# Identity matrix loaded first, more filler products at the start, expert gate product two turns earlier

### What is the reference?

```python
xn = layernorm(x)                       # x: (1, 2048, 128)
q, k, v = split(xn @ w_qkv.T)           # 16 heads of 64
q = q*cos + rotate_half(q)*sin + fenc   # the same for k
attn = softmax(q @ k.T * 64**-0.5)
y_attn = (attn @ v) @ w_out.T + b_out
gates, idx = top_k(softmax(xn @ w_router.T), 2)   # 8 experts, capacity 320
hidden = silu(xn @ w_gate.T)                      # 256 wide
y_ffn = sum_e combine[:, e] * (hidden @ w_down[e].T)
out = x + y_attn + y_ffn
```

### What was edited?

The identity is loaded in front of the first chunk of x. The 32 products of constants stay; when the first chunk has landed, 18 more run, and 8 more between its transposes and the first key product. The gate product "hd" moves from turn 57, the second of the last pair, to turn 55, the last of the pair before.

```diff
-WARM = {("xt", 0): 32}
+WARM, WARM_NORMALISED, WARM_LEFT = 32, 18, 8
...
-             ("hd",): 57, ("rank", 2): 57, ("rank", 3): 58, ...
+             ("hd",): 55, ("rank", 2): 57, ("rank", 3): 58, ...
...
+            load(ident[:, :], ident_in, ident_here)
             load_x(0)
-            load(ident[:, :], ident_in, ident_here)
             load(w_raw[:, :], w_in[0], w_here)
...
+            def warm(count):
+                for _ in range(count):
+                    mm(scores_at[:, 1, 0:2 * P], share[:, 0:P], share[:, :])
...
                 if ev == ("xt", 0):
                     pe.wait_ge(consts_set, 1)
-                for _ in range(WARM.get(ev, 0)):
-                    mm(to[:, 0:2 * P], share[:, 0:P], share[:, :])
+                    warm(WARM)
+                    pe.wait_ge(x_here[0], 16)
+                    warm(WARM_NORMALISED)
...
                     if c == 0:                      # event "kk", the key product
                         pe.wait_ge(wl_done, p + 1)
+                    if n == 0:
+                        warm(WARM_LEFT)
                     if p == 0:
                         wait_read(pe, ("xt", c))
```

More of the change, by code:

```diff
@@ L114 @@
 EXPERT_AT = {("gh",): 44, ("gl",): 44, ("lt",): 56, ("rank", 0): 56, ("rank", 1): 56,
-             ("hd",): 57, ("rank", 2): 57, ("rank", 3): 58, ("ct",): 59, ("ex", 0, 0): 60, ("ex", 0, 1): 61, ("ex", 1, 0): 61, ("ex", 1, 1): 61}
+             ("hd",): 55, ("rank", 2): 57, ("rank", 3): 58, ("ct",): 59, ("ex", 0, 0): 60, ("ex", 0, 1): 61, ("ex", 1, 0): 61, ("ex", 1, 1): 61}
 def make_plan():
```

### What does the profiler show before the change?

One profiled execution on the slowest core, in us unless ns is written; L12 is line 12 of the kernel. 1 busy time (PEld: TensorE's weight loads), 2 busy tenths in 40 slices (PEclk: granted clock), 3 DMA queues, 4 the chain that ended last, 5 costly groups with the idle time before them and its releaser, 6 DMA issues.

```text
span 280.8 us, 6304 instructions; the slowest of 8 cores (274.9 to 280.8 us)
## 1 busy us (share of the span) xinstructions
PE 259.4 (92%) x2385; PEld 193.3 (69%) x2385; DVE 212.2 (76%) x417; ACT 140.7 (50%) x268; POOL 175.0 (62%) x118
## 2 busy tenths in 40 slices
PE   8389989999899999999999999999998999799994
PEld 8275547677677767876787678767776776577553
DVE  0768586888887888788878887888788877569471
ACT  2148647565446554645464555455556455545121
POOL 0204503568769975997599759975997677533720
PEclk9659999999999999999999999999999999999998
DMA  6998002611221121112111211121111116000000
GB/s 72 308 252 240 29 1 71 168 26 39 65 59 32 38 69 39 39 38 62 45 33 37 66 45 34 37 65 41 31 37 39 40 41 187 2 0 2 0 4 19
DMA packets 10573, 17.20 MB, mean 61 GB/s; under 512 B 2502, under 2 KB 4264, under 8 KB 10288
## 3 DMA queue, kind: packets, MB, share of 16 engines
q1 hardware_dynamic: 10544, 16.81, 23.9%
HBM read 9.33 MB, written 0.13 MB: 34 GB/s over the span
## 4 chain that ended last, share of the span: by engine, by line
PE 74%; DVE 12%; issue 6%; ACT 3%; DMA 3%; SPq 1%; DVEq 0%; ACTq 0%
PE ring L438 23%; PE scores_at L438 21%; PE oT L438 21%; PE k_bank L438 9%; DVE mparts L937 5%; DMA probs<-in_x 2%; DVE k_bank L917 1%; ACT mwide L742 1%; DVE cos L830 1%; DMA k_turn<-k_sin 1%; DVE probs L814 1%; ACT v L757 1%; SPq L414 1%; DVE mneg L942 0%; DVE k_sin L904 0%
## 5 line engine op out<-in xcount | busy, mean ns | idle before, releaser
L354 POOL TENSOR_TENSOR sums<-sums,probs 128x1024 f32<-128x1024 f32 x45 | 107.2, 2382 | 32.0 <-ACT probs L663 29.4
L937 DVE TENSOR_REDUCE mparts<-ring 128x1 f32<-128x512 f32 x128 | 82.1, 683 | 28.0 <-PE ring L438 27.9
L663 ACT ACTIVATE probs<-scores_at 128x1024 f32<-128x1024 f32 x64 | 66.1, 1033 | 45.1 <-PE scores_at L438 45.1
L438 PE MATMUL oT<-probs,v 128*64 128x256 f32 x512 | 62.5, 385 | 0.0
L438 PEld LDWEIGHTS oT<-probs,v 128*64 128x64 f32 x512 | 33.8, 136 | 21.0 <-issue 6.6
L438 PE MATMUL scores_at<-qh,kh 64*128 64x256 f32 x256 | 42.0, 322 | 2.9 <-issue 1.4
L438 PE MATMUL scores_at<-qh,kl 64*128 64x256 f32 x256 | 36.6, 278 | 0.0
L438 PE MATMUL scores_at<-ql,kh 64*128 64x256 f32 x256 | 36.6, 278 | 0.0
L438 PE MATMUL scores_at<-mq,share 64*128 64x256 f32 x256 | 36.5, 277 | 0.0
L438 PEld LDWEIGHTS scores_at<-qh,kh 64*128 64x128 f32 x256 | 24.5, 184 | 16.9 <-issue 14.3
L723 ACT CAST kh<-k_bank 128x512 fp32r<-128x512 f32 x32 | 19.0, 592 | 25.5 <-DVE k_bank L917 20.9
(11 more groups left out here) (131 smaller groups left out, 436.5 us busy)
## 6 DMA issues: line engine op xcount, KB each, us to landing
k_turn<-k_sin SPq DMA_DIRECT2D x112, 64.0 KB, 2.1
w_raw<-in_w SPq DMA_DIRECT2D x6, 192.0 KB, 2.7
probs<-in_x SPq DMA_DIRECT2D x4, 256.0 KB, 7.5
cos<-in_cos SPq DMA_DIRECT2D x4, 256.0 KB, 10.3
sin<-in_sin SPq DMA_DIRECT2D x4, 256.0 KB, 10.7
swapped<-in_swapped SPq DMA_DIRECT2D x1, 1024.0 KB, 12.9
swapped<-in_wd SPq DMA_DIRECT2D x1, 1024.0 KB, 5.0
probs<-in_four SPq DMA_DIRECT2D x4, 196.0 KB
```

Source lines behind the costliest of these rows:

```text
L354: eng.tensor_tensor(to, to if n > 1 else old, new, ALU.add).then_inc(summed, 1)
L438: return pe.matmul(o, l, r, start=start, stop=stop, skip_group_check=True)
L663: act.activation(probs[:, t % SLOTS, :, :, :].rearrange("p a b c -> p (a b c)"), scores_at[:, :, :].rearrange("p a b -> p (a b)"), ACT.Exp ...
L937: dve.tensor_reduce(mparts[:, OWN_BLOCKS * h + i_q, c:c + 1], to[:, :], AX.X, ALU.max).then_inc(emptied["dve"], 1)
```

### What were the times without the change?

| what | value |
|---|---|
| median of 3 timed runs | 282.71 us (280.92 to 298.5) |
| profiled execution: its own time, its span | 282.6 us, 280.8 us (core 5, the slowest) |
| spans of cores 0 to 7 | 276.4, 274.9, 279.8, 276.8, 277.3, 280.8, 278.6, 280.5 us |
| mean clock of cores 0 to 7 | 0.997, 0.998, 0.978, 0.997, 1.000, 0.979, 0.986, 0.979 |
| PE busy | 259.4 us (92% of the span) |
| chain that ended last, by engine | PE 74%, VectorE 12%, "issue" 6% |
| core 5 from 10 to 20 us | clock 0.50 to 0.52, PE busy 6.9 us |
| core 4 from 8 to 25 us | clock 1.00 |

### Did it help?

Change in run time: +0.78%.

| | before | after |
|---|---|---|
| median of 20 runs | 284.02 us (280.92 to 298.5) | 284.88 us (282.88 to 310.57) |
| ratio, with its 95% interval | | 1.0078 (1.0054 to 1.0102) |
| profiled execution: its own time, its span | 282.6, 280.8 us | 282.88, 281.1 us |
| mean landing of the first chunk of x, eight cores | 5.23 us | 6.39 us |
| latest of the eight landings | 7.47 us | 8.42 us |

The kernel became slower by 0.8%. (The comparison uses undisturbed runs alone; in some executions all cores of a die run at a lower clock.) The early loss of clock is gone, as hoped: in the slowest core, the clock row of the page (40 slices of the span, tenths of full speed) shows none at 10 to 20 us, but one at 49 to 56 us.

The account below looks back on a forecast made before the run. TensorE was taken to bound the kernel, its start set by the first chunk of x. Gains of 1.2 us there and 0.2 us from the gate product took 282.71 to about 281.2, stated as 281.0 us, range 278.5 to 283.4.

Parts of the forecast that it names:

- The late cores keep the full clock: At the start: 18 and 8 filler products cut TensorE's idle stretch to about 2 us, saving 2.6 us on core 5.
- The identity puts the landing back by 0.9 us, and the early cores have slack: At the load of x: 64 KB ahead of 256 KB delays the landing 0.9 us; early cores can absorb later transposes.
- later waits swallow a part: After 20 us: of the 1.7 us gained by then, later waits leave 1.2 us at the end.
- The products cost only early cores, and those about 1 us: At the start of early cores: the 18 products end after the data is ready, so transposes come about 1 us later.
- The gate product gains 0.2 us: Before the last pair: it fills the 1.14 us wait for the maxima and removes TensorE's 0.37 us wait; net 0.2 us.
- The strongest way to the other side: At the start: the later chunk lets the clock fall before the 18 products, which run at half speed, giving 284 us.

### Why was the prediction wrong?

The prediction said 281.0 us, 1.7 below the 282.71 then known, with a range of 278.5 to 283.4. The kernel took 284.88 us, 0.8% more than before over 20 runs each. Of the 3.9 us between the two, 1.3 lie in the starting value: three runs of the kernel before had given 282.71 us, twenty gave 284.02. (The sum itself, 1.4 us off 282.71, is 281.3, not 281.2; the last step to 281.0 has no reason.)

**The main cause of the longer time is the identity in front of the first chunk.** With the identity put back behind x, and all else as changed, the ratio to the kernel before fell from 1.0078 to 1.0011. On the chip of that run, the kernel with the identity first and only the gate product back in its old turn had 1.0077 and took 1.2 us longer. With the identity first and no added products the ratio was 1.0132.

- *The late cores keep the full clock.* Right: in three profiles with the added products no core of 24 lost the clock at 8 to 20 us, in three without them 18 of 24 did. From the landing of x to the first scores the core with the latest x took 34.2 us in place of 36.5, so 2.2 us came of the 2.6 that had been counted. In the time, where x is late, the products are worth 0.54% (1.5 us); 1.8 us had been counted (2.6 us, of which seven tenths were to reach the end).
- *The identity puts the landing back by 0.9 us, and the early cores have slack.* This is the step that failed. 0.9 us at the landing were to leave 0.6 at the end, as later waits swallow a part; with the products in place the identity costs 1.2 to 1.9 us, and without them the kernel stood 1.32% above the one before. The mean landing went from 5.2 to 6.4 us in the profiles, and on top the weights now come so close behind x that GpSimd's split lies on VectorE's normalisation in all eight cores: 2.06 to 2.10 us where four had 1.12.
  The early cores had no slack to give: which core is late changes from one execution to the next (the latest landing of the kernel before was on core 5 in one profile, at 7.47 us, and on core 4 in the other, at 6.46), and the delay lies on all. On one chip, the mean span of the fastest core and that of the slowest were 275.5 and 281.1 us for the kernel before (23 undisturbed runs), 277.5 and 284.2 with the identity first and no added products (6 runs), 277.1 and 282.5 with the identity first, the products and the gate product back (10 runs), and 276.6 and 281.4 with the products and the identity behind x (11 runs).
  Nor do later waits swallow much. That was read from cores 5 and 4 of the kernel before, 6.9 us apart at 20 us and 3.5 at the end. Two rows of core 4 account for it:

```profile
15.45 0.47 PE L438 MATMUL scores_at<-xh,minus 128*128 128x512 f32 x1 [1.69 <-ACT xh L678]
...
48.43 0.70 DVE L917 TENSOR_TENSOR k_bank<-k_bank,k_turn 128x512 f32<-128x512 f32 x1 [2.48 <-DMA k_turn<-k_sin]
```

  The first is a wait that the late core does not have, and behind it the two are 5.1 us apart. The second is an accident of core 4: its second key turn came late, where core 5 waits 0.76 us. Against core 1, whose first two turns were on time, core 5 is 5.9 us behind at 21 us, at the first scores (43.93 against 38.00 us) and at the end. From 21 us on a delay reaches the end whole.
- *The products cost only early cores, and those about 1 us.* Half right. With x first, transposes of an early core start at 9.11 us with data ready at 7.27. Beyond it the 52 added instructions (26 products, 26 weight loads) moved TensorE's 16 KB instruction reads onto the first key turn of the second pair: it is late on 8 of 24 cores with the products and on none of 24 without. TensorE then waits 1.4 to 1.9 us, and 7 of these 8 lose the clock behind it, which costs such a core 3 to 4 us (202.5 and 203.3 us against 199.3 from first scores to last pair). The prediction had no term for this.
  In each of the three profiles with the products the slowest core is one of these: 281.1 us as changed, 281.9 with the identity behind x, 282.9 with the gate product back. As changed, the slowest of the other cores took 279.8 us, 1.0 less than the slowest of the kernel before. And in all 19 undisturbed timed runs of the changed kernel the slowest core's mean clock is 0.983 to 0.994, so that it had lost the clock somewhere (the cores without a loss show 0.996 to 1.000 in the profile). In the profile, then, the gain came about on the cores that it was forecast for, and other cores set the time. With the same filler work in half as many instructions and the identity behind x the first turn was on time on all eight cores, but the kernel's time, 0.999 (0.9952 to 1.0029), did not improve beyond noise: its slowest core lost the clock behind a late second turn. So the weight of the late loss in the total stays open.
- *The gate product gains 0.2 us.* Wrong in sign: on the cores it costs 0.26 us, since it waits 0.48 us for its ring bank and VectorE's shorter chain then waits for TensorE's row sums. Undone alone it changed nothing that can be measured (1.0077).
- *The strongest way to the other side* was a clock lost before the 18 products. This did not happen; they ran at full speed, 18 in 2.41 us. The 284 us it named came about by another way.

The parts do not add up: with x first, products and gate product together bring nothing (1.0011), with x late the products bring 1.5 us. They mend what the load order breaks.

### What carries over to other kernels?

A load put in front of the first one that everything waits for was paid here by every core, and cost more than its bytes, since what lies behind it moved closer together; price such a load from all cores, not from the slowest core of one execution. Before counting on later waits to swallow a delay, compare two cores between which nothing else happened: here what was left of the delay at 21 us reached the end whole. Filler products are worth what they hold up only where the data is really late; behind early data they are work on the path, so let them end before it is ready. And adding instructions moves the engine's instruction reads along the program: compare where these fall in both traces, beside the transfers that are waited for.

### What did the runs show of the hardware?

- A 16 KB instruction read that started 0.6 to 0.9 us behind the last issue of a transfer within SBUF (four issues of 64 KB): the transfer landed 2.7 to 3.6 us after that issue had ended, in place of 1.5. This holds for all 20 such cases among the first two key turns of the second pair in eight profiles. Where the read started 0.99 us behind it or later, the transfer was on time in all but three cases.
- Filler products of 256 columns and of 128 columns both began 0.21 us apart. With 256 columns the distance fell to 0.12 us, as at the full clock, after 14 to 30 products (at 4.0 to 7.4 us); with 128 columns it stayed at 0.21 us through all 58, for 12.4 us without a gap, and the transposes behind them still took 2.0 us in place of 1.13.
- A wait of 1.9 us at 43.5 us, with the clock at full speed before it, was followed by a clock of 0.65 and 0.50 in the windows from 44 to 52 us on core 1, though TensorE was busy without a gap from 48 us on.
